# GpSimd's picking matrix and constants placed behind VectorE's norms, and its split of key chunk 1 behind VectorE's first query split

**Profiler page.** The page is one execution under the profiler, slowest core; times in us unless marked ns, Lnnn a source line. Parts: engine busy times, 40 slices in busy tenths (PEclk is TensorE's granted clock), DMA queues, the critical chain, the costliest instruction groups (busy, mean ns, idle before and its releaser), DMA issues. The chain is left out here.

```text
span 1520.2 us, 33554 instructions
## 1 busy us (share of the span) xinstructions
PE 1427.0 (94%) x13733; PEld 603.8 (40%) x13773; DVE 1225.8 (81%) x1667; ACT 1058.1 (70%) x1876; POOL 109.5 (7%) x220
## 2 busy tenths in 40 slices
PE   7999999699888799999999999999999999999956
PEld 3677878444445222232232222222222322322234
DVE  5666565644677999999999999999999999997044
ACT  1412211122345499999999999999999999999931
POOL 0000000300276200000000000000000000000010
PEclk9999999799999799999999999999999999999975
DMA  7822300011110100000000000000000000000000
GB/s 239 293 91 87 138 35 1 22 36 40 37 35 19 22 2 2 2 2 1 2 2 2 2 2 2 2 2 2 1 2 2 2 2 1 2 2 2 2 1 14
DMA packets 31752, 43.71 MB, mean 29 GB/s; under 512 B 4469, under 2 KB 27834, under 8 KB 30714
## 3 DMA queue, kind: packets, MB, share of 16 engines
q1 hardware_dynamic: 31610, 41.69, 8.2%
HBM read 41.16 MB, written 0.52 MB: 27 GB/s over the span
## 5 line engine op out<-in xcount | busy, mean ns | idle before, releaser
L1545 ACT ACTIVATE x_probs<-banks 128x512 f32<-128x512 f32 (+1 forms) x1632 | 876.4, 630 | 30.6 <-PE banks L1446 25.2
L1587 DVE TENSOR_REDUCE x_cmax<-banks 128x2 f32<-128x986 f32 x780 | 859.4, 1174 | 12.0 <-PE banks L1461 10.5
L1479 PE MATMUL banks<-x_probs,v_nat 128*9 128x256 f32 x6464 | 511.8, 384 | 3.0 <-ACT x_probs L1545 0.9
L1446 PE MATMUL banks<-x_qb,kT 64*128 64x512 bf16 (+1 forms) x1632 | 324.1, 379 | 3.7 <-ACT x_probs L1545 3.7
L1461 PE MATMUL banks<-kT,x_qa 64*128 64x493 bf16 x1560 | 300.5, 382 | 6.0 <-DVE x_cmax L1587 5.3
L1461 PEld LDWEIGHTS banks<-kT,x_qa 64*128 64x128 bf16 x1560 | 75.1, 93 | 338.9 <-DVE x_cmax L1587 262.9
L1446 PEld LDWEIGHTS banks<-x_qb,kT 64*128 64x128 bf16 (+1 forms) x1632 | 144.0, 94 | 99.9 <-ACT x_probs L1545 45.3
L1479 PEld LDWEIGHTS banks<-x_probs,v_nat 128*9 128x9 f32 x6464 | 96.9, 88 | 206.8 <-issue 178.6
L496 ACT ACTIVATE a_pr<-a_ms,a_nmax 128x6404 f32<-128x6404 f32 x8 | 45.1, 5641 | 148.4 <-DVE a_nmax L393 148.4
L420 DVE COPY a_pT<-banks 128x512 f32<-128x512 f32 (+1 forms) x104 | 69.0, 670 | 57.8 <-PE banks L305 57.8
L326 PE MATMUL banks<-a_pT,a_ctx 128*128 128x128 f32 (+1 forms) x816 | 109.7, 278 | 4.7 <-DVE a_pT L420 4.7
(11 more groups left out here) (239 smaller groups left out, 942.3 us busy)
## 6 DMA issues: line engine op xcount, KB each, us to landing
a_ms<-in_fside_1xSxS_dram SPq DMA_DIRECT2D x6, 3202.0 KB, 10.5
a_ms<-in_fside_1xSxS_dram SPq DMA_DIRECT2D x10, 512.0 KB, 5.5
a_chunk<-in_ctx_dram SPq DMA_DIRECT2D x12, 256.0 KB, 4.8
p_chunk<-in_ctx_dram SPq DMA_DIRECT2D x12, 256.0 KB, 3.2
a_ms<-in_fside_1xSxS_dram SPq DMA_DIRECT2D x1, 1154.0 KB, 7.1
m_w<-in_L_ffn_w_gate_dram SPq DMA_DIRECT2D x16, 64.0 KB, 1.8
m_w<-in_L_ffn_w_up_dram SPq DMA_DIRECT2D x16, 64.0 KB, 2.0
m_w<-in_L_ffn_w_down_dram SPq DMA_DIRECT2D x16, 64.0 KB, 1.9
```

The source lines that it names most:

```text
L1446: pe.matmul(bank[0:rows, :], kT[half, pair_of(u), kt * P:kt * P + rows], qb[half, u % 2, :], start=True, stop=True).then_inc(ring_ready, 1)
L1479: mm = pe.matmul(ps[ACC][at:at + HD + 1, first:first + n], vn[0:rows, kt, 2 * pair_of(u) + h, :], probs[0:rows, (u * KT + kt) % PB, h, fir ...
L1545: nc.scalar.activation(probs[0:rows, tile % PB, h, :], bank_of(item)[0:rows, :], ACT.Exp).then_inc(ring_done, 1)
L1587: nc.vector.tensor_reduce(cmax[:, u % 2, job // PIECES, job % PIECES, :], big[:, M_BANK + 2 * (n % 2):M_BANK + 2 * (n % 2) + 2, 0:PN], AX_ ...
```

**Old kernel.**

| | before |
|---|---|
| time, median of 3 | 1517.96 us (1517.66 to 1520.9) |
| profiled execution, its own time | 1522.0 us |
| profiled execution, span | 1520.2 us |
| granted TensorE clock, mean | 0.97 |
| PE busy | 1427.0 us (94%) |
| DVE busy | 1225.8 us (81%) |
| ACT busy | 1058.1 us (70%) |
| POOL busy | 109.5 us (7%) |

**Computes.**

```python
x = x + _L0_xattn_ref(_layernorm(x), ctx_1024, ctx_1024, fside, W1, b1, W2, b2)
x = x + _L0_ffn_ref(_layernorm(x), gate_w, expert_bias, w_gate, w_up, w_down, ...)   # experts
x = x + _L1_xattn_ref(_layernorm(x), ctx_1024, ctx_1024, Wq, bq, Wk, bk, Wv, bv, Wo, bo)
x = x + _L1_ffn_ref(_layernorm(x), ...)

def _L0_ffn_ref(x, ...):                       # 16 experts, top 8, one shared expert
    scores = sigmoid(x @ gate_w.T)
    _, inds = top_k(scores + expert_bias, 8)
    selected = scores[inds] / sum(scores[inds]) * 2.826
    h = silu(x @ w_gate.T) * (x @ w_up.T)      # each expert
    y = sum over experts of combine * (h @ w_down.T)
    return y + shared expert

def _L1_xattn_ref(q, k, v, ...):               # 16 heads of 8
    qh = (q @ Wq.T + bq); kh = (k @ Wk.T + bk); vh = (v @ Wv.T + bv)
    return softmax(qh @ kh.T * 8 ** -0.5) @ vh @ Wo.T + bo
```

**Modification.** In the experts GpSimd waits for all eight norms (`xn_ready`) before it makes the picking matrix, and for the turned weights' copy (`split_kept`) before it fills the constants; VectorE applies the norms ahead of the router's copy, where it came after it. In key preparation GpSimd waits for VectorE's first query split (`q_split`) before it splits chunk 1.

```diff
@@ moe_ffn_0, gpsimd
             nc.gpsimd.memset(weight[:, :, :], 1.0).then_inc(pool_made, 1)
+            pool.wait_ge(xn_ready, ST)
             link(nc.gpsimd.memset(pick[:, :, :], 0.0))
             for part in range(PARTS):
                 made = nc.gpsimd.affine_select(out=pick[:, :, :], in_=pick[:, :, :],
...
             made.then_inc(pool_made, 1)
+            pool.wait_ge(split_kept, 1)
             g["prefetched"].constants(nc, g)
@@ moe_ffn_0, vector
             layer_norm_stats(nc, link, x, stats, mv, rstd, ST, var_ready)
+            dve.wait_ge(std_ready, 1)
+            layer_norm_apply(nc, link, xn, x, mv, rstd, ST, xn_ready)
             dve.wait_ge(router_turned, 1)
             nc.vector.tensor_copy(routerT[:, :], ps[2][:, 0:E]).then_inc(router_kept, 1)
-            dve.wait_ge(std_ready, 1)
-            layer_norm_apply(nc, link, xn, x, mv, rstd, ST, xn_ready)
@@ project_keys, gpsimd
             for c in range(CHUNKS):
+                if c == 1:
+                    pool.wait_ge(q_split, 1)
                 split_keys(c)
```

**Estimate beforehand.** Two short stretches, each bounded by a chain through several engines, not by GpSimd's own work. About 6.3 us gained less up to 2.0 us, likeliest 4.8: 1517.96 - 4.8 gives 1513.2 us, range 1511.0 to 1516.0.

**Effect.** The kernel needs nearly the same time, 0.45% less.

The changed kernel takes 1514.44 us (median of 7 runs, 1513.28 to 1517.65); the kernel before, run beside it, 1520.9 us (median of 7, 1517.66 to 1525.1). The ratio is 0.9955, with a 95% interval of 0.9941 to 0.9970. The traced execution took 1522.0 us before, with a span of 1520.2 us, and 1514.25 us after, with a span of 1512.5 us.

The account below looks back on a forecast made before the run.

Parts of the forecast that it names:

- The main cause: Experts, ahead of the router: VectorE's eight norms take 6.78 us beside GpSimd's three 2.2 us selects, 2.14 us without them.
- The gain of 6.3 us at TensorE's first transpose of the normed tiles: Experts: norms end at about 278.3 as TensorE comes free, in place of its first transpose at 284.70; about 6.3 us gained.
- The held router add: Experts: VectorE's add arrives near 285.1, in GpSimd's third select; loses up to 2.0 us, some hidden by TensorE's gate products.
- the clock: Expert loop's start: TensorE, idle behind the router, gets the lower clock for some 7 us; about 1521 us; slower 0.03.
- Key preparation at zero: Key preparation: VectorE's shorter first query split only lengthens its 1.44 us wait for TensorE; chunk 1 still ready; counted zero.
- The constants in the expert loop at zero: Expert loop: GpSimd's four memsets of constants fall beside VectorE work that reads PSUM; counted as nothing.

**Why the prediction held, and which step of it was off.**

**The main cause.** GpSimd's selects and memsets held VectorE's norms in SBUF, and the change takes them out of the norms' way; the experts got 3.8 us shorter by it (127.32 to 123.53). The eight norms fell from 6.78 to 2.14 us, and TensorE's first transpose moved from 12.0 to 5.4 us into the experts. With GpSimd's two waits alone the norms take 2.14 us and the kernel 1515.81 us; with VectorE's new order alone they take 8.42 us and the kernel 1521.36 us, against 1520.89 of the kernel before, run beside them. So the waits make the gain, and the order adds to it once they are there: the experts up to the copy of the turned weights took 25.37 us before, 22.06 with the waits alone and 19.92 with both. I had named the selects alone as what holds the norms; the last norm ended behind the start of a memset of constants (284.64 and 284.44 us of the span), so the memsets held them too. The two waits were not run apart.

The Trainium skill, page "SBUF — State Buffer", section "SBUF: two separate sides", says that VectorE and GpSimd share a pair of ports, and that whoever starts first keeps it for a whole instruction while the other waits; on VectorE's side this concerns instructions in a two-port mode, and those with two inputs in SBUF against a GpSimd instruction that reads SBUF. The trace agrees: the router's add, with both inputs in SBUF, took 0.29 us with no GpSimd instruction beside it and 1.95 us where it came inside a select, which reads and writes SBUF, and it ended 0.14 us behind that select.

**The gain of 6.3 us at TensorE's first transpose of the normed tiles** was right: 6.6 measured (12.01 us into the experts before, 5.42 after). Some of it is a piece that I had not listed: the small `tensor_scalar` at the end of the statistics took 0.58 us beside the memset of the picking matrix and takes 0.17 now.

**The held router add** was right: I forecast that VectorE's add ahead of the top 8 would now come during GpSimd's third select and lose up to 2.0 us, partly hidden by TensorE's gate products. It is 1.66 us longer. 6.6 less 1.66 is 4.9, and the copy of the turned weights came 5.45 us earlier, so about 0.5 us was hidden: before, TensorE was still at its products when the split weights were ready and began to turn them 0.54 us later (297.41 us of the span), with the change 0.07 us later. With the third select left out the add took 0.29 us and that copy came another 1.77 us earlier.

**The step that was off is the clock.** That TensorE, idle behind the held router, gets the lower clock in the first experts stood in the forecast only as the way to a slower kernel, priced at 7 us, and at nothing in the sum (and 4.8 us gained with 7 lost would make 1520.2 us from 1517.96, not the 1521 that I wrote). The fall came, small: while TensorE waited for the held split weights and then for VectorE's copies, its granted clock went from 1.00 to 0.50 in the first expert. The stretch from the copy of the turned weights to key preparation then took 103.61 us, against 101.95 before and in every kernel whose clock stayed up there. With six products that nobody reads put into TensorE's gaps the clock stayed at 1.00 and the stretch was 101.95 us again. So the term belongs into the sum with 1.66 us: 5.45 less 1.66 is the 3.8 us by which the experts got shorter, where I had 4.8.

The Trainium skill, page "TensorE: Matmul & The Clock Gate", section "What's actually happening", says that a clock gate passes half or all of the pulses by how busy the array has been lately. The trace agrees: the levels here are 0.50 and 1.00, and the fall follows a stretch that was mostly idle.

**Key preparation at zero** was right: GpSimd's wait ahead of chunk 1, alone in the kernel before, gives a ratio of 0.9997 (0.9983 to 1.0010), since VectorE's wait for TensorE grew from 1.44 to 4.49 us as the query split shrank.

**The constants in the expert loop at zero** agree with the traces: beside the memsets (292.59 to 296.8) VectorE's products with an operand in PSUM took 0.68 and 0.69 us, as in later experts.

**The rest of the measured 6.5 us** was not in the prediction at all. The last stage comes out in two lengths: 57.6 or 57.7 us in three traces (the changed kernel, GpSimd's two waits alone, the change without the third select), 60.0 to 60.3 in five, and 58.5 with nine unread products at the end of the experts. The short one has the clock back at 1.00 over its last products, the long one keeps 0.50. 26 further runs of the kernel before fall into 9 of 1517.6 to 1518.2 us and 17 of 1520.0 to 1524.1; after, 6 of 7 lie at 1513.3 to 1514.7 and one at 1517.65. The mean granted clock of each run goes with this: 0.973 in each of the 9 and 0.969 to 0.971 in the 17 before, 0.974 to 0.976 in the 6 and 0.971 in the one after. Of 18 later runs of the kernel before, 6 lie at 1517.5 to 1518.1 us and 12 at 1520.8 to 1523.6. That the lower times are those with the short last stage is inferred from this and from the traced executions (0.970 with the long stage before, 0.974 with the short one after). Within the lower groups the middle values are 1517.9 and 1514.4, a difference of 3.5 us, near the 3.8 of the experts; the medians differ by 6.5 because most runs moved to the lower group. My forecast of 1513.2 us started from a median of three runs, two of which lay in the lower group, as most runs of the changed kernel do. That the number came so near to 1514.44 is in that part luck: from 1520.9 the same sum gives 1516.1. Nor need each run have the fall in the first expert: one run of the change and three of its part in the experts alone show a mean clock of 0.976 or 0.977 and 1512.6 to 1513.3 us, 1.1 to 1.8 us under the 1514.4; none of these was traced.

What decides between the two lengths is left open. It is not the time at which the stage starts: the change with six unread products in TensorE's gaps starts it within 0.1 us of the change itself, and took 60.03 us in its trace, which is of the fastest of its nine runs; with nine unread products at the end of the experts it starts 2.7 us later than before and took 58.53. What does go with the length is where in the stage the clock changes. Its last fall ahead of the chosen paths' products comes 26.8 to 26.9 us behind the stage's first copy in the three traces with the short stage, where the clock is back at 1.00 by 44.0 us, and 27.2 to 27.6 us behind it in the five with the long one, where it stays at 0.50. In the trace with 58.5 us it falls 29.8 us behind that copy and is back at 43.5. This is a match in one trace of each kernel and not a cause shown. It doesn't look like chance alone, as the kernels differ: 6 of 7 runs of the change lie in its lower group, and the nine with the six unread products, at 1516.8 to 1518.8 us with a mean clock of 0.971 or 0.972, show no lower group at all. No run here isolated it.

**What to carry to other kernels.**

GpSimd's share of 7% says nothing of what it costs: ask which VectorE instructions with operands in SBUF run beside its long ones, since each can be held until the running one ends. Fills that nobody needs yet belong beside VectorE work on PSUM, and cutting them into shorter instructions ahead of a critical add would shorten the hold (argued, not run). Where an early stage gets shorter, look at the new gaps of TensorE and at its granted clock, and compare stage by stage, as a last stage with two lengths can add 2.7 us to a gain of 3.8.

**What the runs showed that I had not expected.**

- The norms' end was fixed by GpSimd's instruction boundaries: with VectorE's new order alone they started 1.7 us earlier and ended where they had, and the eight norms took 8.42 in place of 6.78 us.
- With the change, gaps of TensorE of 1.91 and 2.10 us with 0.62 us of work between them (and one spread product in the second) brought its clock down; with GpSimd's waits alone the gaps were 0.92 and 2.10 us, and the clock did not fall.
- A stage that no line of the change touches differed by 2.7 us between the traces of before and after, and the difference found between them is in the granted clock: its last twelve products took 3.66 and 2.08 us.
